# A second buffer for normalised rows, an earlier place for their transposes, and a smaller GpSimd descriptor reservation, in a recurrent layer with a feed-forward layer behind it

### What does this kernel compute?

```python
def _layernorm(x, axis=-1, eps=1e-5): ...
x = x + _layernorm(attn(_layernorm(x), W, b))
x = x + _layernorm(ffn(_layernorm(x), w_fc, w_proj))

def attn(x, W, b):                     # C = 2048
    params = einsum('btc,dc->btd', x, W) + b
    gates, values = split(params, 2, axis=-1)
    # hidden[t] = sigmoid(gates[t]) * hidden[t-1] + tanh(values[t])
    return associative_scan(...)

def ffn(x, w_fc, w_proj):              # H = 5120, both weights ternarised
    h = square(relu(einsum('bsd,hd->bsh', x, tern(w_fc))))
    return einsum('bsh,dh->bsd', h, tern(w_proj))
```

### What was edited?

Five things, one of which rests on another:

- `rows()` puts the transpose of a row tile ahead of the load of the next tile, and both into one step, so that a tile takes three steps where it took four.
- The main loop advances `rows()` in six slots of a chunk (0, 2, 3, 5, 6, 7) where it did in eight (0, 2, 3, 4, 8, 10, 11, 12).
- Normalised rows go by turns into `xn` and the new `xnb` (4096 bytes of each partition).
- The transposes count on four semaphores where they did on two.
- The descriptor reservation of GpSimd's DMAs is set to 4096 bytes of each partition, where it was left at its default.

```diff
--- before.py
+++ after.py
@@ -134,10 +134,9 @@
             yield
             do("norm1", n)
             yield
+            do("turn1", n)
             if n + 1 < T // P:
                 do("row_in", n + 1)
-            yield
-            do("turn1", n)
             yield
 
 
@@ -440,7 +439,7 @@
                 if j == 4:
                     for tt in range(TF):
                         do("x3_in", 0, tt)
-            elif j in (0, 2, 3, 4, 8, 10, 11, 12):
+            elif j in (0, 2, 3, 5, 6, 7):
                 step(ROWS)
             twice = phase[0] == "tern" and j in (6, 9)
             if phase[0] != "tern":
@@ -533,7 +532,7 @@
 
 
 def build_program():
-    nc = bass.Bass("TRN2", target_bir_lowering=False)
+    nc = bass.Bass("TRN2", target_bir_lowering=False, dynamic_dma_scratch_size=4096)
 
     x_d = nc.dram_tensor("x", [T // P, P, C], F32, kind="ExternalInput").ap()
     w_d = nc.dram_tensor("W", [NP, 2, 2, P, 8 * P], F32, kind="ExternalInput").ap()
@@ -602,6 +601,7 @@
         wx2 = sb(cf, "wx2", [P, 2, 3, 1024], QDT)
         cf.close()
         sb(est, "below", [P, 39 * 1024], FP8)
+        xnb = sb(est, "xnb", [P, C], BF16)
 
         pt = contextlib.ExitStack()
         for i in range(4):
@@ -660,7 +660,7 @@
 
 
         d_const, d_xin, d_xs, d_xh = sem("d_const"), sem("d_xin"), sems("d_xs", 3), sem("d_xh")
-        d_w, d_slab, d_turn = sems("d_w", NW), sems("d_slab", 3), sems("d_turn", 2)
+        d_w, d_slab, d_turn = sems("d_w", NW), sems("d_slab", 3), sems("d_turn", 2 * TA)
         d_xr, d_x1, d_q, d_wq = sems("d_xr", 2), sems("d_x1", 2), sems("d_q", 3), sems("d_wq", 10)
         d_x3, d_hs, d_q7, d_w7 = sems("d_x3", 2), sems("d_hs", NST), sems("d_q7", 2), sems("d_w7", 7)
         d_pc, d_xb, d_out = sems("d_pc", NPC), sems("d_xb", 2), sems("d_out", 2)
@@ -692,11 +692,11 @@
             return n - 2 if n else 1
 
         def turn_nth(n):
-            return sum((m // 2 - n // 2) % 2 == 0 for m in range(EARLY, n + 1))
+            return sum((m - n) % (2 * TA) == 0 for m in range(EARLY, n + 1))
 
         def row_of(n):
 
-            return (xs[n - 1], xne[n - 1]) if 0 < n < EARLY else (xin, xn)
+            return (xs[n - 1], xne[n - 1]) if 0 < n < EARLY else (xin, (xn, xnb)[n % 2])
 
         def xr_nth(k, tt):
             return TA * k + tt if k else 1
@@ -769,8 +769,8 @@
                         k, tt = divmod(n, TA)
                         p.wait_ge(s_norm1, w("norm1", n))
                         p.wait_ge(s_gemm1, w("gemm1", k - 2, NP - 1))
-                        e.dma_start(out=xnT[k % 2][:, :, tt * P:(tt + 1) * P], in_=xn[:, :],
-                                    transpose=True).then_inc(d_turn[k % 2], 16)
+                        e.dma_start(out=xnT[k % 2][:, :, tt * P:(tt + 1) * P], in_=row_of(n)[1][:, :],
+                                    transpose=True).then_inc(d_turn[n % (2 * TA)], 16)
                     elif what == "w_in":
                         n, = at
                         if n >= NW:
@@ -912,7 +912,8 @@
                             p.wait_ge(s_even, (k + 1) * TA)
                             p.wait_ge(s_odd, (k + 1) * TA)
                         else:
-                            p.wait_ge(d_turn[k % 2], 16 * turn_nth(k * TA + TA - 1))
+                            for n in range(k * TA, k * TA + TA):
+                                p.wait_ge(d_turn[n % (2 * TA)], 16 * turn_nth(n))
                         for role in range(2):
                             if k == 0:
                                 p.wait_ge((s_wgate, s_wvalue)[role], 2 * j + 2)
@@ -1322,8 +1323,8 @@
                         p.wait_ge(s_rs1, 2 * w("stats1", n))
                         if n == EARLY:
                             p.wait_ge(s_turn, 2)
-                        elif n > EARLY:
-                            p.wait_ge(d_turn[(n - 1) // TA % 2], 16 * turn_nth(n - 1))
+                        elif n > EARLY + 1:
+                            p.wait_ge(d_turn[(n - 2) % (2 * TA)], 16 * turn_nth(n - 2))
                         x, out = row_of(n)
                         e.activation(out=out[:, :], in_=x[:, :],
                                      func=AF.Identity, bias=s1["nm1"], scale=s1["rs1"]).then_inc(s_norm1, 1)
```

### Where does the old version spend its time?

The page is one execution under the profiler, slowest core; times in us unless marked ns, Lnnn a source line. Parts: engine busy times, 40 slices in busy tenths (PEclk is TensorE's granted clock), DMA queues, the critical chain, the costliest instruction groups (busy, mean ns, idle before and its releaser), DMA issues.

```text
span 3072.6 us, 55714 instructions; the slowest of 8 cores (3049.1 to 3072.6 us)
## 1 busy us (share of the span) xinstructions
PE 2967.6 (97%) x21060; PEld 2072.7 (67%) x21060; DVE 1656.2 (54%) x2449; ACT 1193.4 (39%) x1871; POOL 325.9 (11%) x518
## 2 busy tenths in 40 slices
PE   6899999889999999999999999999999999999997
PEld 5788889778888845877878778784444444444443
DVE  3465556667777467223867566223444544544454
ACT  4456665445445366554545544331111111111111
POOL 0011111111111111111111111110000000000000
PEclk9999999999999999999999999999999999999999
DMA  8889998887888797555566674229333332333331
GB/s 282 262 259 285 257 271 252 209 236 227 232 222 254 209 296 218 172 176 153 177 187 174 196 190 133 69 91 317 122 98 107 125 125 98 115 128 106 107 117 69
DMA packets 295497, 562.61 MB, mean 183 GB/s; under 512 B 141760, under 2 KB 187968, under 8 KB 281152
## 3 DMA queue, kind: packets, MB, share of 16 engines
q1 hardware_dynamic: 259360, 399.64, 45.9%
q0 software_dynamic: 35872, 159.40, 15.1%
HBM read 372.85 MB, written 154.66 MB: 172 GB/s over the span
## 4 chain that ended last, share of the span: by engine, by line
PE 77%; DMA 11%; DVE 5%; issue 3%; SPq 2%; ACT 2%; POOL 1%; DVEq 0%; ACTq 0%; POOLq 0%
PE psB L1002 15%; PE psA L1002 15%; PE psA L920 15%; PE psA L986 10%; PE psB L986 10%; PE psA L959 7%; DMA xnT<-xn 4%; PE psB L959 3%; PE psB L945 1%; DMA slab<-W 1%; DMA xr<-W 1%; DVE st L1065 1%; DVE st L1013 1%; DMA xr<-x 1%; DMA pc<-h_s 1%
## 5 line engine op out<-in xcount | busy, mean ns | idle before, releaser
L920 PE MATMUL psA<-xnT,wt 128*128 128x256 bf16 x8192 | 925.5, 275 | 35.6 <-DMA xnT<-xn 26.9
L920 PEld LDWEIGHTS psA<-xnT,wt 128*128 128x128 bf16 x8192 | 807.5, 99 | 137.0 <-issue 38.3
L1002 PE MATMUL psA<-w,hs 128*128 128x512 fp8e4 x1600 | 351.2, 379 | 0.9 <-DVE hs L1227 0.9
L1002 PE MATMUL psB<-w,hs 128*128 128x512 fp8e4 x1600 | 351.2, 379 | 0.0
L1057 DVE TENSOR_TENSOR_SCAN hTr<-gt,hTr 128x256 f32<-128x256 f32 x246 | 181.3, 742 | 303.0 <-ACT hTr L1348 302.0
L1002 PEld LDWEIGHTS psA<-w,hs 128*128 128x128 bf16 x1600 | 156.5, 98 | 189.9 <-issue 1.3
L1002 PEld LDWEIGHTS psB<-w,hs 128*128 128x128 bf16 x1600 | 156.5, 98 | 188.8
L959 PE MATMUL psA<-xn1T,wq 128*128 128x512 bf16 x1088 | 237.8, 379 | 1.9 <-ACT zb L1421 1.9
L1343 ACT ACTIVATE gt<-psA,bT_sb 128x256 f32<-128x256 f32 x256 | 120.4, 470 | 246.2 <-PE psA L920 234.3
L1366 ACT ACTIVATE slab<-slab 128x1024 f32<-128x1024 f32 x160 | 168.9, 1055 | 114.6 <-DMA slab<-wfc 91.2
L986 PE MATMUL psA<-xn1T,wq 128*128 128x256 bf16 x1792 | 206.2, 273 | 1.3 <-ACT zb L1400 1.0
(11 more groups left out here) (110 smaller groups left out, 3270.0 us busy)
## 6 DMA issues: line engine op xcount, KB each, us to landing
slab<-wfc SPq DMA_DIRECT2D x160, 512.0 KB, 6.9
slab<-wpj SPq DMA_DIRECT2D x160, 512.0 KB, 5.0
pc<-h_s SPq DMA_DIRECT2D x64, 640.0 KB, 6.1
h_s<-hst_b POOLq DMA_DIRECT2D x140, 256.0 KB, 3.3
xr<-x POOLq DMA_DIRECT2D x32, 1024.0 KB, 8.8
x_s<-xr POOLq DMA_DIRECT2D x32, 1024.0 KB, 8.5
xb<-x_s SPq DMA_DIRECT2D x64, 512.0 KB, 4.8
out<-xb POOLq DMA_DIRECT2D x62, 512.0 KB, 3.2
```

The source lines that it names most:

```text
L920: mm = e.matmul(bank[:, role * CHA:(role + 1) * CHA], wt[:, j, role, ct * P:(ct + 1) * P], xnT[k % 2][:, ct, :], start=(ct == 0), stop=(ct ...
L1002: mm = e.matmul(bank, rows[:, ht, :], w7[m, c][:, ht, :], start=(ht == 0), stop=(ht == HH - 1))
```

### What were the times without the change?

| | before |
|---|---|
| median of three runs | 3068.87 us (3061.08 to 3574.69) |
| span of the profiled execution, slowest core | 3072.6 us |
| spans of the eight cores | 3049.1 to 3072.6 us |
| TensorE matmul busy, share of the span | 2967.6 us, 97% |
| VectorE busy | 1656.2 us, 54% |
| ScalarE busy | 1193.4 us, 39% |
| GpSimd busy | 325.9 us, 11% |
| the matmuls of the recurrent layer (L920) | 8192, 925.5 us busy, until 1061.2 us |
| TensorE idle before them | 35.6 us, of it 26.9 us in 7 waits for the transposing DMA |
| load of a row tile (xin), from issue to landing, 480 to 1060 us | 6.1 / 7.7 / 9.0 us (min / median / max) |
| transposing DMA (xnT), from issue to landing | 5.5 / 10.7 / 22.7 us (min / median / max) |

### What was predicted before the run?

TensorE was taken to bound the recurrent layer, busy but for waits at some chunk starts. From 3069 us, 35 won and 18 lost to late loads gave 3052 us, likeliest range 3028 to 3080 us.

### Faster or slower?

The kernel now needs 1.6% more time.

The change made the kernel slower. The changed kernel took 3121.52 us in the median (3119.22 to 3125.02), beside 3073.72 us for the kernel before; the ratio is 1.0163, with a 95% interval of 1.0137 to 1.0189. The median of before counts one run that the chip made in a slower state, 3574.69 us, while the ratio compares fast runs only. Run again on another chip the ratio was 1.0139 (1.005 to 1.0229).

The account below looks back on a forecast made before the run.

Parts of the forecast that it names:

- TensorE's 26.9 us of waits for the transposed rows: Recurrent layer, starts of some chunks: 7 waits for the second row tile, all to go with its transpose seven slots sooner.
- the slow matmuls behind them: After a long TensorE wait, a slot's 32 matmuls took 5.84 and 5.42 us instead of 3.66, about 2 us more.
- what could be won: TensorE in the recurrent layer: 27 us of waits plus 8 us of slow matmuls after four long ones, at most 35 us.
- the smaller reservation: GpSimd's DMA descriptors: the smaller reservation was priced at nothing, since GpSimd is 11% busy.
- the late load: SyncE's queue: next row lands about 15 us after the step began, statistics two slots (7 us) or one (3.7 us) behind.
- the step from VectorE's wait to TensorE's: Weight-ternarising chunks: VectorE waits about 19 us, has 15 free, passes some 4 us to TensorE in each of nine, up to 36.
- the softening: Four banks ahead and a first tile running a chunk ahead were to halve the late load's loss from 36 to 18 us.
- the clock: TensorE's slower matmuls after long waits, counted only as a gain: about 2 us for each of four waits, 8 us.
- The way named to the other side: ScalarE, stuck behind late statistics, holds back banks in 13 chunks by 6 us each: 78 against 35 won, giving 3112 us.

### Why was the prediction wrong?

The forecast was 3052 us, 17 us faster than before, in a range of 3028 to 3080 us. The kernel took 3121.52 us, 1.0163 of before (1.0137 to 1.0189).

**The main cause.** The loads of the next raw rows come too late for their statistics, and the join, which TensorE needs, stands behind these statistics. Two parts of the change do it together: the load is issued behind a transposing DMA whose issue holds SyncE (up to 8.4 us), and it stands only two, one or no slots of 3.5 us ahead of the statistics, where it stood five. VectorE waited 90.2 us for rows on the slowest core, against 1.9 us before, and TensorE waited 68.6 us for joins, against 16.8. Of the 68.6 us, 16.6 came behind a residual row of the join that GpSimd loaded late; the trace shows GpSimd held by the same statistics, but with the load back ahead of the transpose 9.9 us of this kind stayed, so a part of it has a cause that is open. Either of the two parts taken back removes the loss: with the load ahead of the transpose again, slots as changed, the kernel took 0.998 of before (0.9943 to 1.0018); with the old slots and the new order 0.9883 (0.9797 to 0.9969). So does a second buffer for raw rows that sends each load one tile earlier, with order and slots kept: 0.9988 (0.9943 to 1.0032). The smaller descriptor reservation of GpSimd alone took 0.9956 (0.9911 to 1.0002) and is not the cause.

One kernel shows that waits for rows are not the only way to lose. With the cycle of the changed kernel shifted by two steps (loads in slots 3 and 7 in place of 0 and 5), the waits for rows fell to 7.7 us, and yet TensorE waited 111.6 us for joins and the kernel took 1.0254 of before (1.0207 to 1.0301). There the joins came late behind waits of ScalarE, 10.2 to 11.4 us each, for a store of the ternary weights; what made the store late was not tested. It also shows that two slots between load and statistics are not too few everywhere: from slot 3 to 5 VectorE has a join and its statistics to do (2.7 and 2.5 us), from slot 0 to 2 it has neither.

**What held.** The prediction said that TensorE's 26.9 us of waits for the transposed rows would all go, and with them the slow matmuls behind them: no such wait is in the trace after. It put what could be won at 35 us at most; the kernel with the new order and the old slots won 1.2% or some 36 us. That match is in part luck: its interval is wide (some 10 to 62 us), and the 26.9 us were those of the slowest core, while the other seven had waited 6.2 to 19.9 us. It priced the smaller reservation at nothing, and no cost was measured. And it named the late load, its distances of two slots and one, and an issue of 7.43 us ahead of it (measured 2.9 or 6.2 us in the median, by the buffer that was transposed).

**What failed, first: the step from VectorE's wait to TensorE's.** The prediction reckoned that VectorE would wait 19 us in a chunk, had 15 us free, and so would pass on only 4 us, in nine chunks. The wait was far shorter, 90.2 us over the rows of 14 chunks or 6.4 us for each chunk, well inside the free time, and TensorE still stood still at the joins for 52 us more than before. Free time is spread over a chunk, while a wait sits at one place in an in-order queue; what counts is what stands right behind it. Here that is the join that empties the bank which TensorE needs next: 14.38 us of wait for a row became 20.72 us of idle TensorE at 172 us into the run (4.24 us before), while VectorE was busy for less than half of that stretch of 100 us (44.56 us).

**Second: the softening.** The prediction halved the loss, from 36 to 18 us, because four banks lie ahead and the first tile would run ahead by a chunk. Running ahead is what hurt at the start. The steps taken before chunk 2 stayed as many as before, while a tile now needs three instead of four, so the cycle shifted by two steps, and the load of row tile 6 and its statistics fell into the same slot of chunk 1. The one wait of 20.72 us stands there. It was 4.24 us before, and 10.02 and 9.58 us in the two kernels that keep the transpose ahead of the load but give the two slots of their own. Of the 29 us of additional idle time of TensorE, 27 lie before 300 us on the slowest core. After that, gain and loss about cancel there: 26.9 us of waits for transposed rows went, and the waits for joins rose from 8.5 to 35.8 us.

**Third: the clock.** The prediction counted the slower clock only as a gain, about 2 us for each of four waits removed. The new waits cost it again: the mean granted clock of TensorE was 0.86 in 100 to 200 us and 0.91 in 200 to 300 us, where it was 0.95 and 1.00, and the transposes of the hidden states were busy 13.1 us longer for the same 502 instructions. Sixteen of them took 3.65 us at a granted clock of 0.50, behind 6.99 us of idleness, and 2.61 us at 1.00 in the kernel before. The Trainium skill, page "TensorE: Matmul & The Clock Gate", Part 1, describes a gate with two levels, 1.2 and 2.4 GHz; the 0.50 and the 1.00 of the trace agree with it.

**The way named to the other side.** It put 78 us on ScalarE holding back the banks, 3112 us in all. The measured time is near to that, but the path was another: ScalarE did stand 117.3 us for the scales of the rows (27.7 us before), yet TensorE waited only 3.0 us for ScalarE's tanh, and 68.6 us for VectorE's join. The measured 1.6% lies within the 2% to which the prediction gave 0.94; what it missed is the upper end of its range, 3080 us, because it took a loss of 18 us for a late load where the joins alone cost 52 us and the slower instructions 15.

### What carries over to other kernels?

When a load is moved, count the slots between its issue and the instruction that reads it, in every phase of the schedule and in the transition before the steady state too; a generator that yields fewer times also shifts everything behind it. Compare that distance with issue plus landing of what now stands ahead of it in the queue, and judge a wait by what stands right behind it in the in-order queue, not by the engine's free time. Where order and placement are changed together, try the order with the old placement: here that took 0.9883 of before (0.9797 to 0.9969), and the two together 1.0163.

### What did the runs show of the hardware?

The issue of a transposing DMA of a tile of 128 x 2048 (bf16, from SBUF to SBUF) held SyncE for times that differed much: 3.4 / 7.1 / 11.2 us (min / median / max) before, 1.7 to 8.1 us with the old slots and the new order. What sets them was not tested. The load of a row behind it was late by that, and not by its own transfer: from issue to landing it took 6.7 us in the median behind the transpose and 7.7 us ahead of it. The Trainium skill, page "DMA: Bandwidth & Descriptors", section "Queues, rings and completion order", says that what SyncE issues shares one row of rings, whose descriptors each DMA engine takes up in order. The transfer of the transpose might then have been expected to delay the load; the landing times show no such delay, only the hold at the issue.

A transpose ahead of the load also landed sooner itself, 7.6 us in the median after the change and 6.0 us with the old slots, against 10.7 us before. With nothing but the load put back ahead of the transpose in the changed kernel it was 11.4 us, so the order does it. That the megabyte of the load then runs beside it fits this and was not tested by itself.

A reservation of 4096 bytes for GpSimd's DMAs showed no cost in this kernel: with the reservation alone the time was 0.9956 of before (0.9911 to 1.0002). From issue to landing the 1024 KB row loads of the join took 9.9 us in the median there and 8.8 us before, their stores 8.2 and 8.5 us, the h_s stores 3.4 and 3.3 us.
